# Weight splitting moved between stages, overflow positions earlier, and maxima by one matmul each, in a routed FFN kernel

### Which function is being tuned?

```python
def ffn(x, gate_w, w1, w2, w3, sw1, sw2, sw3):           # x: 4 x 256 x 256
    t = x.reshape(-1, 256)
    weights, indices = top_k(softmax(t @ gate_w.T), 2)
    for e in range(16):                                   # inner width 176
        w_e = sum(where(indices == e, weights, 0.0))
        y = y + swiglu(t, w1[e], w3[e], w2[e]) * w_e[:, None]
    return y + swiglu(t, sw1, sw3, sw2)                   # shared, inner width 352

x_dq = fp8_quant_dequant(layernorm(x))    # scale = 448 / max(amax over the whole tensor, 1e-12)
c_dq = fp8_quant_dequant(ctx)
x = x + einsum('bmk,bkn->bmn', x_dq, c_dq) + mask
x = x + ffn(layernorm(x), gate_w, w1, w2, w3, sw1, sw2, sw3)
```

### What was edited?

The order of the unit list is gone: up and down units have semaphores of their own. ScalarE makes all 16 up high parts ahead of the routed steps (it made six there before) and leaves four down units (experts 12 to 15) for the first four steps. VectorE's low units of a step stand behind the split of the next tile and ahead of the gate product; they stood at the end of the step. The overflow positions (`spill_slots`, `spill_ready`) follow right after the overflow table, around the second shared add; ten spills are issued ahead of the first scatter instead of eight. The third shared down projection stands behind the first tile's transposes on TensorE. Each of the two maxima across partitions is taken by one matmul of ones with a diagonal of the partial maxima, where there were two matmuls with a reduce between them.

```diff
-UNITS = tuple(("down", e) for e in range(RAW)) \
-    + tuple((part, e) for e in range(RAW, E) for part in ("up", "down")) \
-    + tuple(("up", e) for e in range(RAW))
+UPS = tuple(range(RAW, E)) + tuple(range(RAW))
 LO_AT = {-1: 1, **{s: 2 - s % 2 for s in range(RAW)}, **{s: 1 for s in range(RAW, E - 1)}}
-HI_AT = {s: 1 for s in range(E - 2)}
+LO_LATER = tuple((part, e) for e in range(RAW + 2, E) for part in ("up", "down")) + tuple(("up", e) for e in range(RAW))
...
-            g.memset(ones_row[:, :], 1.0)
+            g.memset(ones_sq[:, :], 1.0)
...
+        def wait_up(eng, e):
+            eng.wait_ge(lo_up_made, UPS.index(e) + 1)
+
+        def wait_down(eng, e):
+            eng.wait_ge(lo_down_made, e + 1)
...
                 pool.wait_ge(x_placed[b], 16 * 2 * TOPK)
-            for q in range(TOPK * (NT - 1) - 6):
+            for q in range(TOPK * (NT - 1) - 4):
                 spill(q)
             for j in range(MAXT):
                 scatter(j)
-                if j < 6:
-                    spill(TOPK * (NT - 1) - 6 + j)
+                if j < 4:
+                    spill(TOPK * (NT - 1) - 4 + j)
...
-            def split_hi(unit):
-                part, e = unit
-                act.wait_ge(w_loaded[e], 32)
-                lo, hi = cols(unit)
-                last = a.activation(w_hi[:, hi], lo_raw[:, lo], ACT.Copy)
-                if part == "down":
+            def up_hi(*experts):
+                for e in experts:
+                    act.wait_ge(w_loaded[e], 32)
+                    a.activation(w_hi[:, up_cols(e, WROW)], lo_raw[:, up_cols(e, WMAIN)], ACT.Copy).then_inc(hi_up_made, 1)
+
+            def down_hi(*experts):
+                for e in experts:
+                    act.wait_ge(w_loaded[e], 32)
+                    a.activation(w_hi[:, down_cols(e, WROW)], lo_raw[:, down_cols(e, WMAIN)], ACT.Copy)
                     if e >= STACK_TMP:
-                        wait_lo(act, "down", e - STACK_TMP)
-                    last = a.activation(stack_hi[:, e % STACK_TMP, :], hi_raw[:, stack_cols(e)], ACT.Copy, scale=upper)
-                last.then_inc(w_hi_made, 1)
-
-            units = iter(UNITS)
-
-            def split_some(n):
-                for _ in range(n):
-                    unit = next(units, None)
-                    if unit is not None:
-                        split_hi(unit)
+                        wait_down(act, e - STACK_TMP)
+                    a.activation(stack_hi[:, e % STACK_TMP, :], hi_raw[:, stack_cols(e)], ACT.Copy, scale=upper).then_inc(hi_down_made, 1)
...
-            split_some(1)
+            down_hi(0)
             normalise(B + 2)
+            down_hi(1, 2)
             shared_silu(0)
-            split_some(1)
+            down_hi(3)
             keep_xT(4)
             keep_xT(5)
-            split_some(2)
+            down_hi(4, 5)
+            up_hi(8)
             shared_silu(1)
             normalise(B + 3)
+            up_hi(9)
             shared_silu(2)
             keep_xT(6)
             keep_xT(7)
-            split_some(2)
+            up_hi(10, 11)
             shared_silu(3)
-            split_some(1)
             act.wait_ge(chosen_made, B)
             a.activation(logits, logits_ps, ACT.Copy).then_inc(logits_kept, 1)
-            split_some(2)
-            for n in range(4, LAST_BATCH):
-                shared_silu(n)
-                split_some(2)
+            down_hi(6, 7)
+            up_hi(12, 13, 14)
+            shared_silu(4)
+            up_hi(15, 0)
+            shared_silu(5)
+            up_hi(1, 2)
+            shared_silu(6)
+            down_hi(8, 9, 10)
+            up_hi(3)
+            shared_silu(7)
+            down_hi(11)
+            up_hi(4)
+            shared_silu(8)
+            up_hi(5, 6, 7)
...
+                if s in (-2, -1, 0, 1):
+                    down_hi(s + 14)
...
-                split_some(HI_AT.get(s, 0))
...
-            def largest(one, n):
-                dve.wait_ge(amax_row, n)
-                v.tensor_reduce(one, am_ps[n - 1][0:1, 0:P], AX.X, ALU.max).then_inc(amax_one, 1)
-
-            def scales(part, rec, scale, scale20, dq, n, done):
+            def spread(n, part):
+                v.tensor_scalar(diag[n - 1], ident[:, :], part, None, ALU.mult).then_inc(amax_part, 1)
+
+            def scales(big, rec, scale, scale20, dq, n, done):
                 dve.wait_ge(amax_all, n)
-                link(v.tensor_scalar(part, am_ps[n - 1][:, P:P + 1], 1e-12, None, ALU.max))
-                link(v.reciprocal(rec, part))
-                v.tensor_scalar(dq, part, 1.0 / FP8_MAX, None, ALU.mult)
+                link(v.tensor_reduce(big, am_ps[n - 1][:, 0:P], AX.X, ALU.max))
+                link(v.reciprocal(rec, big))
+                v.tensor_scalar(dq, big, 1.0 / FP8_MAX, None, ALU.mult)
                 v.tensor_scalar(scale20, rec, FP8_MAX, 2.0 ** 20, ALU.mult, ALU.mult)
                 v.tensor_scalar(scale, rec, FP8_MAX, None, ALU.mult).then_inc(done, 1)
...
+            def up_lo(e):
+                dve.wait_ge(hi_up_made, UPS.index(e) + 1)
+                if raw(e):
+                    dve.wait_ge(up_done, e + 1)
+                c = up_cols(e, WMAIN)
+                v.tensor_tensor(w_lo[:, c], lo_raw[:, c], w_hi[:, up_cols(e, WROW)].bitcast(F32), ALU.subtract).then_inc(lo_up_made, 1)
+
+            def down_lo(*experts):
+                for e in experts:
+                    dve.wait_ge(hi_down_made, e + 1)
+                    c, st = down_cols(e, WMAIN), stack_cols(e)
+                    v.tensor_tensor(w_lo[:, c], lo_raw[:, c], w_hi[:, down_cols(e, WROW)].bitcast(F32), ALU.subtract)
+                    v.tensor_tensor(w_hi[:, st], hi_raw[:, st], stack_hi[:, e % STACK_TMP, :].bitcast(F32), ALU.subtract) \
+                        .then_inc(lo_down_made, 1)
...
-            v.tensor_reduce(am_c, am_c2, AX.X, ALU.max).then_inc(amax_part, 1)
+            dve.wait_ge(consts_made, 1)
+            link(v.tensor_reduce(am_c, am_c_all, AX.X, ALU.max))
+            spread(1, am_c)
             magnitude(2)
-            largest(gc, 1)
             link(magnitude(3))
-            v.tensor_reduce(am_x1, am_x, AX.X, ALU.max).then_inc(amax_part, 1)
-            scales(am_c, rec_c, sc_c, sc_c20, dq_c, 1, ctx_scale_made)
-            largest(gx, 2)
-            scales(am_x1, rec_x, sc_x, sc_x20, dq_x, 2, x_scale_made)
+            link(v.tensor_reduce(am_x1, am_x_all, AX.X, ALU.max))
+            spread(2, am_x1)
+            scales(big_c, rec_c, sc_c, sc_c20, dq_c, 1, ctx_scale_made)
+            scales(big_x, rec_x, sc_x, sc_x20, dq_x, 2, x_scale_made)
...
-            lo = iter(UNITS)
...
-            split_lo(v, next(lo))
+            down_lo(0)
...
             choose(3)
-            split_lo(v, next(lo))
...
             slots(3)
             shared_mul(3)
-            split_lo(v, next(lo))
+            down_lo(2)
...
-            split_lo(v, next(lo))
-            split_lo(v, next(lo))
+            down_lo(3, 4)
             shared_mul(4)
-            split_lo(v, next(lo))
+            down_lo(5)
             shared_mul(5)
-            split_lo(v, next(lo))
+            down_lo(6)
             overflow_tiles()
+            spill_slots()
             add_z(1)
-            split_lo(v, next(lo))
+            spill_ready()
+            down_lo(7)
             shared_mul(6)
-            split_lo(v, next(lo))
+            up_lo(8)
             shared_mul(7)
-            split_lo(v, next(lo))
+            down_lo(8)
             shared_mul(8)
-            spill_slots()
-            spill_ready()
             link(v.memset(hbuf, 0.0))
-            split_lo(v, next(lo))
+            up_lo(9)
             add_z(2)
-            split_lo(v, next(lo))
+            down_lo(9)
             tile_experts()
+            later = iter(LO_LATER)
...
@@ -751,6 +766,9 @@
                         dve.wait_ge(xT_hi_made, n + 1)
                         v.tensor_tensor(xT_lo[:, n % 2, :], xT_ps[n % 2][:, 0:D], xT_hi[:, n % 2, :].bitcast(F32),
                                         ALU.subtract).then_inc(xT_split, 1)
+                for _ in range(LO_AT.get(s, 0)):
+                    part, e = next(later)
+                    (up_lo if part == "up" else down_lo)(e)
                 if exists(s + 1):
                     n = s + 1
                     dve.wait_ge(silu_made, n + 1)
@@ -763,10 +781,6 @@
                     dve.wait_ge(hT_hi_made, s + 1)
                     v.tensor_tensor(hT_lo[:, s % 2, :], hT_ps[:, 0:D], hT_hi[:, s % 2, :].bitcast(F32),
                                     ALU.subtract).then_inc(hT_split, 1)
-                for _ in range(LO_AT.get(s, 0)):
-                    unit = next(lo, None)
-                    if unit is not None:
-                        split_lo(v, unit)
...
-            def amax(n, part):
+            def amax(n):
                 pe.wait_ge(amax_part, n)
```

(102 more changed lines are left out.)

### What did one profiled run look like?

The page is one execution under the profiler, slowest core; times in us unless marked ns, Lnnn a source line. Parts: engine busy times, 40 slices in busy tenths (PEclk is TensorE's granted clock), DMA queues, the critical chain, the costliest instruction groups (busy, mean ns, idle before and its releaser), DMA issues.

```text
span 159.6 us, 2768 instructions
## 1 busy us (share of the span) xinstructions
PE 123.1 (77%) x741; PEld 101.2 (63%) x741; DVE 111.5 (70%) x319; ACT 94.8 (59%) x261; POOL 84.1 (53%) x118
## 2 busy tenths in 40 slices
PE   0266122799999999799999997797999999887700
PEld 0123111558677888476878887696999999875500
DVE  1787899889674786898888885685656555413784
ACT  3373991462736584736889878785766676664000
POOL 6789403148667771037767787773444444460000
PEclk9999999999999999999999999999999999999985
DMA  4899999999999993803224331752333210003953
GB/s 149 230 397 386 201 322 261 315 353 406 395 399 401 405 397 116 136 4 103 60 66 137 111 101 62 166 176 94 94 108 82 80 46 4 0 0 88 375 196 131
DMA packets 21359, 30.14 MB, mean 189 GB/s; under 512 B 7288, under 2 KB 15676, under 8 KB 21216
## 3 DMA queue, kind: packets, MB, share of 16 engines
q1 hardware_dynamic: 17328, 24.68, 47.1%
q0 software_dynamic: 4016, 5.29, 12.2%
HBM read 20.43 MB, written 13.33 MB: 212 GB/s over the span
## 4 chain that ended last, share of the span: by engine, by line
PE 37%; DVE 18%; DMA 17%; issue 11%; POOL 9%; ACT 5%; SPq 0%; POOLq 0%; DVEq 0%; ACTq 0%
PE bank L857 9%; PE bank L987 9%; DMA x<-mask_dram 8%; PE bank L870 5%; DMA lo_raw<-y_pairs 4%; DVE w_lo L222 4%; DMA y_pairs<-mx,ints 3%; POOL y_pairs L331 3%; POOL x_slots L325 2%; PE bank L965 2%; POOL small L304 2%; DVE x L670 2%; DVE stats L521 2%; PE bank L842 2%; PE bank L1000 2%
## 5 line engine op out<-in xcount | busy, mean ns | idle before, releaser
L331 POOL DMA_INDIRECT y_pairs<-mx,ints x31 | 32.3, 1041 | 22.8 <-ACT mx L497 16.4
L987 PE MATMUL bank<-w_hi,xT 128*128 (+1 forms) x92 | 24.1, 343 | 3.4 <-DVE xT L752 2.2
L857 PE MATMUL bank<-r,sw 128*128 128x256 f32 (+1 forms) x96 | 24.7, 406 | 1.0 <-DVE h_plain L585 0.9
L325 POOL DMA_INDIRECT x_slots<-r,ints x14 | 14.9, 1061 | 13.4 <-DVE r L643 9.4
L857 PEld LDWEIGHTS bank<-r,sw 128*128 128x128 f32 (+1 forms) x96 | 17.9, 193 | 4.9 <-DVE h_plain L585 1.8
L222 DVE TENSOR_TENSOR w_lo<-lo_raw,w_hi 128x256 fp32r<-128x256 f32 (+1 forms) x32 | 20.7, 651 | 0.0
L313 POOL DMA_INDIRECT x_slots<-r x16 | 16.8, 1047 | 5.0 <-issue 5.0
L378 ACT ACTIVATE w_hi<-lo_raw 128x256 fp32r<-128x256 f32 (+1 forms) x32 | 19.0, 595 | 0.0
L987 PEld LDWEIGHTS bank<-w_hi,xT 128*128 128x128 f32 x92 | 14.9, 189 | 5.2 <-DVE xT L752 3.9
L752 DVE TENSOR_TENSOR xT<-bank,xT 128x256 fp32r<-128x256 f32 x23 | 9.8, 424 | 11.1 <-ACT xT L477 10.6
L761 DVE TENSOR_TENSOR q_ctx<-q_ctx,bank 128x176 f32<-128x176 f32 x31 | 10.4, 335 | 9.4 <-ACT q_ctx L482 9.4
(11 more groups left out here) (138 smaller groups left out, 306.1 us busy)
## 6 DMA issues: line engine op xcount, KB each, us to landing
lo_raw<-weights_dram SPq DMA_DIRECT2D x16, 480.0 KB, 12.1
x_slots<-lo_raw SPq DMA_DIRECT2D x1, 4144.0 KB, 21.9
xg<-x_slots SPq DMA_DIRECT2D x31, 128.0 KB, 2.1
hi_raw<-weights_dram SPq DMA_DIRECT2D x16, 128.0 KB, 12.8
lo_raw<-y_pairs SPq DMA_DIRECT2D x4, 512.0 KB, 5.6
sw<-shared_dram SPq DMA_DIRECT2D x1, 1088.0 KB, 23.5
x<-x_dram SPq DMA_DIRECT2D x4, 256.0 KB, 3.3
r<-context_dram SPq DMA_DIRECT2D x2, 512.0 KB, 7.1
```

The lines of the kernel that those rows point to most:

```text
L325: pool.indirect_dma_start(x_slots, bass.IndirectOffsetOnAxis(ap=spill_i[:, q:q + 1], axis=0), r1[:, i, :], None, bounds_check=MAXT * P - 1 ...
L331: pool.indirect_dma_start(y_dram, bass.IndirectOffsetOnAxis(ap=dest_of[:, j:j + 1], axis=0), yo[:, j % YSLOT, :], None, bounds_check=TOPK ...
L857: last = mm(up_ps[n % 2][0:m, part * S:(part + 1) * S], sw[:, w0:w0 + m], xT_all[:, b, c, :], start=(c == 0), stop=(c == DC - 1))
L987: last = mm(to, half[:, n % 2, c * P:(c + 1) * P], wt[:, bass.ds(e * row + c * UP, UP)], start=(q == 0), stop=(q == 3 * DC - 1))
```

### How long did it take before?

| what | value |
|---|---|
| time, median of 3 runs (lowest to highest) | 160.29 us (160.12 to 160.74) |
| the profiled execution: its own time, its span | 161.3 us, 159.6 us |
| PE busy | 123.1 us (77%) |
| DVE busy | 111.5 us (70%) |
| ACT busy | 94.8 us (59%) |
| POOL busy | 84.1 us (53%) |
| chain that ended last, by engine | PE 37%, DVE 18%, DMA 17%, issue 11%, POOL 9%, ACT 5% |
| chain by line, some | DMA x<-mask_dram 8%, DVE w_lo L222 4%, POOL y_pairs L331 3%, POOL x_slots L325 2% |
| granted TensorE clock, mean | 0.983 |

### What happened to the run time?

New time over old: 1.032, so slower.

The changed kernel took 165.71 us (median of 4 runs, 164.18 to 166.02) against 160.43 us before: a ratio of 1.032, 95% interval 1.027 to 1.036. It is slower by about 5 us, outside the forecast range.

A forecast was written before the change was run, and what follows sets the result against it. It took TensorE to pace routed steps at 2.0 us once raw experts are over, and summed 160.3 - 4.0 (steps) - 0.1 (front) + 1.8 (loss before steps) = 158.0 us; it predicted 157.9 us, range 155.8 to 160.1.

The forecast's parts named there:

- What is given back ahead of the steps: Before the first routed step: expert 15's Up copy delays shared silu 5 some 3 us; net loss 1.5 to 2 us.
- What was to be won back there: Ahead of the routed steps: part of the delay returns, as first tile's transposes skip the last shared down projection; no separate size.
- What is won in the steps: Routed steps: 2.7 + 1.3, about 4.0 us, can be won, where TensorE paces a step at 2.0 us.
- The 1.3: Step after the eight routed steps: 1.3 us to win, its tile copy coming 3.36 us later because the last low part is late.
- The 2.7: Eight routed steps between ScalarE's tile copies at 89.22 and 107.98 us: 18.8 us instead of 16.1, so 2.7 us to win.
- the new place of the low unit: Routed steps: the next tile's split no longer queues behind a low unit; part of the step gain, no separate size.
- The front: Before the first attention update: about 1 us of work goes, but the mask's DMA sets 24.37 us; gain 0 to 0.2 us.
- The spill positions: GpSimd gets them some 5 us earlier than 68.97 us, with four spills, not six, between the scatters.
- The way to no gain: Last weights land nearer 62 us, scatters still hold output buffers: delay 3 us, half the step gain, 161.2 us; no separate chance.

### Why was the prediction wrong?

The main cause: the changed kernel puts the Up copies of experts 8 to 15 into ScalarE's queue ahead of shared silus 1 to 5, while the weights of these experts are still on their way. ScalarE stood 5.37 us for expert 8's weights, which landed at 48.5 us, and 6.7 us in all. Behind that wait stood shared silu 1 (45.20 us before, 49.19 after) and the second normalisation of the last batch, for which TensorE then stood idle for 3.39 us. With nothing changed but the places of these copies, so that each comes when its weights have landed, the kernel took 159.2 us instead of 165.7; four such waits alone, added to the kernel before with no work moved, made 164.2 us out of 160.3.

- The Trainium skill says in "PSUM — Partial Sum Buffer", section "Engine vs sequencer instructions", that the queue of ScalarE is strict FIFO. The trace agrees: silu 1 ran at 49.19 us, right behind the Up copy that had waited, though TensorE had finished its product at 44.39 us.
- **What is given back ahead of the steps: the term that failed.** The prediction had the mechanism, a wait of ScalarE for weights in front of a shared silu, but looked only at expert 15 and silu 5, and put the loss at the first routed step at 1.5 to 2 us. It was 6.1 us (first Up product at 77.34 instead of 71.20 us), because the first such wait came at expert 8 and silu 1; at expert 15's own copy, at 63.24 us, ScalarE no longer waited. The trace before had the numbers for it: the second half of expert 8's weights was issued at 36.91 us, and such a load took 12.8 us in the median, so it was due at about 49.7 us, 4.5 us behind silu 1's old place. In the timeline of the DMA queue's engine, and on the page:

```profile
36.91 0.48 SPq L246 DMA_DIRECT2D hi_raw<-weights_dram  x1
...
hi_raw<-weights_dram SPq DMA_DIRECT2D x16, 128.0 KB, 12.8
```

- **What was to be won back there**, with the first tile's transposes ahead of the last shared down projection, may have come: from the last silu of that stage to the first Up product it took 3.80 us (73.54 to 77.34) instead of 4.44 (66.76 to 71.20). The move was not tried alone.
- **The clock.** That TensorE's clock would fall was not in the prediction. After it had stood idle for 3.39 and 1.36 us, the granted clock was 0.50 from about 51.5 to 58 us, and the shared piece there took 3.76 us. But with small matmuls of no use in the holes the clock stayed full and the median was 165.1 us, only 0.6 us less and within the spread: ScalarE then came sooner to the weights of experts 13 to 15 and waited for those. And in the traced execution of the kernel before with four waits added, the clock did not fall, and it still took 2.7 us more than that kernel (162.99 against 160.30). In the changed kernel, then, the clock's fall came with the waits and isn't the main cause.
- **What is won in the steps: the other term that failed.** The prediction counted 4.0 us: 2.7 over eight steps (between the copies of the tenth and the eighteenth tile), and 1.3 in the step behind them, which waited for the last low part. From the first Up product to the copy of the nineteenth tile the change won 0.65 us (39.49 against 40.14). The 1.3 came: that step took 1.95 us instead of 3.36. The 2.7 did not: the eight steps took 18.62 us instead of 18.76, and the steps ahead of them 18.92 instead of 18.02. VectorE's low unit, now between the next tile's split and the gate product, closed a ring: tile copy, split, low unit, gate product, two copies on ScalarE, next tile copy. It goes round in 2.33 us (tile copies at 98.58 and 100.91 us) where TensorE needs 2.0. The prediction named the new place of the low unit as a gain only, since the split would no longer queue behind it. But in the trace before VectorE stood idle ahead of nine splits between 84 and 116 us until ScalarE's copy came, so there no low unit held the split (us in all, times, longest):

```profile
DVE xT L752 <- ACT xT L477: 5.9, 9, 1.3
```

With the low units alone put back at the end of the step, the eight steps took 17.42 us, but the step behind them 3.36 us again; the whole stretch took 38.12 us and the kernel 164.8 us, 0.9 less than the changed kernel, with intervals that overlap. The new place won in the last of these steps and lost in the others.

- **The whole 4.0 us came in no kernel of the study.** With the low units back at the end of the step, the output buffers held ScalarE for 2.2 to 2.4 us, and TensorE waited 1.1 us for the last low part. With the low units moved back, the Up copies moved later, or both, the stretch was 1.6 to 2.0 us under that of the kernel before. What ScalarE's 0.78 us copies alone are worth there was not tried.
- **The front.** The prediction gave 0 to 0.2 us, since the mask's transfer seemed to hold the first attention update at 24.37 us. In the changed kernel it came at 23.36 us and waited for no mask, so up to 1 us was there; 0.35 us of it is the context's earlier landing in that execution (8.93 against 9.28 us). In two other kernels with the same front the mask held it again, until 24.54 and 24.00 us. From VectorE's first reading of the context to this update, without the wait for the mask, it took 14.6 and 14.9 us in the two traces with the old front and 14.1 to 14.5 us in the six with the new one, so an estimate from them is 0.4 us. The front was not tried by itself.
- **The spill positions** came at 70.32 us instead of the forecast 64, as the shared stage in front of them was some 6 us late; GpSimd's scatters no longer held ScalarE between 84 and 116 us, where most steps took 2.33 us; in the kernels with the low units last, where steps were faster, they held it again.
- **The way to no gain** that the prediction named, 161.2 us, was the right kind of trouble, a wait for weights, but again only for the last of them.

### What carries over to other kernels?

Work that is moved to an idle place of an in-order engine must have its inputs there at that time: check, for every piece moved, its load's issue time plus the usual time to landing against the start of the instruction behind it, from the first piece on and not only for the last. Here ScalarE's idle time was real, and the same copies a few places later turned 165.7 us into 159.2. When an instruction is moved between two others, follow the ring through all engines for the new order: an operation that was behind the chain can stand in it.

### What did the runs show of the hardware that was not expected?

- One fp32 matmul of 128 x 256 in the filler took 0.44 us at the full clock (fourteen in 6.21 us), in two records of the trace each.
- The same load landed at different times: expert 8's Up copy started at 47.37 to 49.08 us in the traced executions of four kernels with the same order of loads.
